# A raw piece of W moved ahead of the last context pieces, and tables for ScalarE and VectorE apart

## The chip, the cores and the metric

The kernel runs on all 8 cores of one Trainium2 chip, each with its own 256 of 2048 tokens and without any exchange between cores. The metric is the device time of the slowest core in microseconds. Three runs of the kernel before took 172.38, 172.95 and 173.19 us, median 172.95; the profile is of the run of 172.38 us.

## The reference

```
x = x + tanh(g_xattn) * fake_quant(layernorm(x)) @ fake_quant(ctx)      # per batch: 1024x2048 @ 2048x2048
h = layernorm(x)
logits = h @ router_W.T ; w = top-2 softmax weights over 8 experts
mid = (h @ lora_A) * w ; inc = mid @ lora_B * 2
x = x + tanh(g_ffn) * (h @ base_W.T + inc)                             # base_W is 2048x2048
```

fake_quant rounds to 256 levels, so that the first product can be done exactly in bf16. The second is done in f32 accuracy by splitting each operand into a high part and a low rest (hi*hi + lo*hi + hi*lo): three matmuls for each tile.

## The kernel before, in words

A core holds 256 tokens (M = 2 tiles of 128 rows). Its work has two stages.

**Context stage.** The 2048x2048 context comes in 16 pieces q = 0 to 15, four to each block c of 512 output columns, 1 MB each (`load_ctx`, L327). ACT turns a piece into uint16 (`ctx_to_u16`, L419), DVE clips and widens it to bf16 (`ctx_widen`, L558) and adds the pieces of a block up (`ctx_sum`), PE multiplies it (`unit_piece`, L847, 8 matmuls). At a block's end PE sums the columns (`col_sums`, L864; for the last piece `col_sums_end`, L872), DVE finishes x1, the input of the second stage (`x1_block`, `x1_last`, L595 and L587), PE transposes it (`transpose_x1`), and ACT and DVE split the transposed block into high and low (`h_hi`, `h_lo`).

**W stage.** base_W comes in 32 pieces i = 0 to 31 of 512 KB (`load_w`, L342). ACT makes the high part (`w_hi`, L427), DVE the low rest (`w_lo`, L649), PE does 12 matmuls (`three`, L877 to L879; the line is shared by all of W's products). Pieces 0 to 5 are *raw*: they multiply x1 before its mean is known, so they can run among the context pieces, one block of x1 behind. They have six buffers of their own (w_raw). All later pieces multiply the centred x1 and go through a ring of six buffers (w_ring) in the memory of the quantised context; they are named W6 to W31 here. Between the stages the last block of x1 is centred (`centre`, L614 on DVE), transposed (`transpose_centred`, L894) and split (`c_hi` L444 on ACT, `c_lo` L676 on DVE); W6 and W7 need that split. The other three blocks are centred on DVE and ACT (`shift` L620 and L623, `shift_hi` L450, `shift_lo` L628); W10 is the first piece that needs `shift_lo(0)`, and needs it before it starts.

**What sets the order.** Every engine runs a list that is written out by the loops below; tables of numbers at the top of the file say behind which context piece q or W piece i a step stands. All loads stand in one queue, SP's, in the order W_AFTER gives: raw piece i behind the load of context piece q. A load of context piece q waits until piece q-5 was converted. Behind the last context piece stand W6, then a wait until all 16 context pieces are converted (`cu_ready` at NC, L358), because the tile `ar_stage` (router and LoRA weights, L359) and the memory of the context stage overlap; then ar_stage, W7 to W11, lb_stage and the rest.

Of the kernel before, what the change touches and what calls it, by code (L numbers as in the profile page):

```python
# [24 lines left out]
NC = NB * CP  # L25
# [26 lines left out]
PIECES += [(n, p) for n in (2, 3) for p in range(WP)]  # L52


W_AFTER = {5: (0,), 9: (1,), 11: (2,), 12: (3,), 15: (4, 5)}

CONVERT_AT = {5: 0, 9: 1, 11: 2, 12: 3}

RAW_AT = {7: 0, 9: 1, 11: 2, 12: 3}


TRANSPOSE_AT = {4: 0, 9: 1, 12: 2}
SPLIT_AT = {6: 0, 10: 1, 13: 2}


LATE = 5

TURN_PE = 4

ROUTER_PE, MEAN_ROWS_PE, MID_PE, TERM_PE, LORA_PE = 15, 6, 21, 20, 23
AR_AT, NORM_AT, ROUTER_AT, MEAN_ROWS_AT, EXP_AT, WEIGHTS_AT, LB_AT, MID_AT = 14, 18, 19, 16, 21, 21, 22, 23
RAW_SUM_AT, SPLIT_SUM_AT, ADD_ROW_AT, OUT_AT = {15: 1, 16: 2, 17: 3, 19: 4, 21: 5}, 21, {18: 0, 19: 1}, 26

SHIFT_AT, SHIFT_HI_AT, SHIFT_LO_AT = {9: 0, 11: 1, 12: 2}, {11: 0, 12: 1, 14: 2}, {11: 0, 12: 1, 14: 2}

# [17 lines left out]
def build(nc, x, ctx, wt, ar, lb, scal, out):  # L96
    es = ExitStack()
    with es:
# [185 lines left out]
        def cols(n):  # L284
            return slice(n * NW, (n + 1) * NW)
# [4 lines left out]
        def tok(m):  # L290
            return slice(m * P, (m + 1) * P)
# [21 lines left out]
        def staged(i):  # L313

            if i < NRAW:
                return wraw[i], w_in[i], 16
            r = (i - NRAW + RING_FIRST) % RING
            return wring[r], w_in[NRAW + r], 16 * ((i - NRAW) // RING + 1)
# [4 lines left out]
        def _(sp):  # L323
            def load_ctx(q):
                if q >= CS:
                    sp.wait_ge(cu_ready, q - CS + 1)
                sp.dma_start(cst[q % CS][:, :, :].rearrange("p k n -> p (k n)"), ctx[q * P:(q + 1) * P, :])\  # L327
                    .then_inc(c_in[q % CS], 16)

            def load_w(i):  # L330
                if i >= NRAW + RING:
                    sp.wait_ge(wl_ready, i - RING + 1)
                elif i >= NRAW:

# [57 lines left out]
        def _(act):  # L392
# [29 lines left out]
            def w_hi(i):
                src, landed, count = staged(i)
                act.wait_ge(landed, count)
                if i >= HL:
                    act.wait_ge(w_used, i - HL + 1)
                act.activation(wh[i % HL][:, :], src[:, :], ACT.Copy).then_inc(wh_ready, 1)  # L427

            def h_hi(c):
                for m in range(M):  # L430
                    act.wait_ge(t_ready, M * c + m + 1)
                    act.activation(rh[:, PK * c:PK * (c + 1), tok(m)],
                                   acc[c % 2][:, m, :].rearrange("p (k t) -> p k t", t=P), ACT.Copy)\
                        .then_inc(rh_ready, 1)
# [12 lines left out]
            def shift_hi(c):  # L447
                part = slice(PK * c, PK * (c + 1))
                act.wait_ge(shifted, 2 * c + 2)
                act.activation(ch[:, part, :], cf[:, part, :], ACT.Copy).then_inc(ch_ready, 1)  # L450
# [7 lines left out]
            for q in range(NC):  # L458
                ctx_to_u16(q)
                if q in SPLIT_AT:  # L460
                    h_hi(SPLIT_AT[q])
                if q in CONVERT_AT:
                    w_hi(CONVERT_AT[q])
            for i in range(len(CONVERT_AT), NRAW + 1):
                w_hi(i)
            centre()
            c_hi()
            for i in range(NRAW + 1, NP):
                w_hi(i)
                if i in SHIFT_HI_AT:  # L470
                    shift_hi(SHIFT_HI_AT[i])
                if i in SQUARES_AT:
                    m = SQUARES_AT[i]
                    act.wait_ge(arl_ready, 1)
# [38 lines left out]
        def _(dve):  # L513
# [47 lines left out]
            def ctx_sum(q):  # L561
                c, p = q // CP, q % CP
                to = csum[c % 2][:, :, :]
                dve.wait_ge(c_conv, q + 1)
                if p == 1:
                    if c >= 2:
                        dve.wait_ge(col_done, c - 1)
                    dve.tensor_tensor(to, ctxq[:, (q - 1) % QS, :, :], ctxq[:, q % QS, :, :], ALU.add)\
                        .then_inc(csum_ready, 1)
                else:  # L570
                    dve.wait_ge(csum_ready, (CP - 1) * c + p - 1)
                    dve.tensor_tensor(to, to, ctxq[:, q % QS, :, :], ALU.add).then_inc(csum_ready, 1)  # L572

            def x1_block(c):
                dve.wait_ge(col_done, c + 1)
                blk = xg[:, :, cols(c)]
                dve.scalar_tensor_tensor(out=blk, in0=colp[c % 2][:, :].unsqueeze(1).to_broadcast([P, M, NW]),
                                         scalar=cd1, in1=blk, op0=ALU.mult, op1=ALU.add).then_inc(col_added, 1)
                dve.wait_ge(pe_unit, M * (CP * c + CP))
                dve.wait_ge(col_added, c + 1)  # L580
                for m in range(M):
                    x1_products(c, m)

            def x1_products(c, m):

                blk = xg[:, m, cols(c)]
                dve.scalar_tensor_tensor(out=blk, in0=acc[c % 2][:, m, :], scalar=cg, in1=blk, op0=ALU.mult,  # L587
                                         op1=ALU.add, accum_out=part1[:, m, c:c + 1]).then_inc(x1_ready, 1)
# [55 lines left out]
            def w_lo(i):  # L644
                src, _, _ = staged(i)
                dve.wait_ge(wh_ready, i + 1)
                if i >= HL:
                    dve.wait_ge(w_used, i - HL + 1)
                dve.tensor_tensor(wl[i % HL][:, :], src[:, :], wh[i % HL][:, :].bitcast(F32),  # L649
                                  ALU.subtract).then_inc(wl_ready, 1)  # L650
# [14 lines left out]
            def h_lo(c):  # L665
                part = slice(PK * c, PK * (c + 1))
                for m in range(M):
                    dve.wait_ge(rh_ready, M * c + m + 1)
                    dve.tensor_tensor(rl[:, part, tok(m)], acc[c % 2][:, m, :].rearrange("p (k t) -> p k t", t=P),
                                      rh[:, part, tok(m)].bitcast(F32), ALU.subtract).then_inc(rl_ready, 1)  # L670
# [79 lines left out]
            for q in range(NC):  # L750
                c, p = q // CP, q % CP
                if q > 0:
                    ctx_widen(q)
                if p and q < NC - 1:
                    ctx_sum(q)
                if q == 1:
                    row_terms()
                if c >= 1 and p == 0:
                    x1_block(c - 1)
                if q in SPLIT_AT:  # L760
                    h_lo(SPLIT_AT[q])
                if q in CONVERT_AT:
                    w_lo(CONVERT_AT[q])
            for i in range(len(CONVERT_AT), LATE):
                w_lo(i)
            x1_last()
            x1_mean()
            centre()
            for i in range(LATE, NRAW):
                w_lo(i)  # L770
# [55 lines left out]
        def _(pe):  # L826
# [141 lines left out]
            for q in range(NC):  # L968
# [8 lines left out]
                if p == CP - 1 and c < NB - 1:  # L977
                    col_sums(c, True)
                if q in TRANSPOSE_AT:
                    transpose_x1(TRANSPOSE_AT[q])  # L980
                if q in RAW_AT:
                    raw_piece(RAW_AT[q])
            for i in range(len(RAW_AT), NRAW):
                raw_piece(i)
                if i == TURN_PE:
                    transpose_centred()
# [67 lines left out]
```

## Time and profile before

| | |
|---|---|
| profiled execution | 172.38 us |
| span of its slowest core (core 2) | 170.7 us; the other cores 168.3 to 170.5 us |
| outside of the span | 1.7 us |
| PE busy | 146.2 us (86%) |
| DVE, ACT busy | 127.5 us, 93.8 us |
| HBM read | 37.82 MB |
| granted TensorE clock | 0.999 on core 2, full speed in every slice |

The engines are PE (TensorE), DVE (VectorE), ACT (ScalarE), and SP, whose queue issues the loads. An engine works through its list in order, so a row that names a wait is the place where the whole list stood still. What counts at any moment is the list that stands still last: a wait on an engine that has time to spare costs nothing. Times in the rows are microseconds from the span's start on core 2.

### The profile page before, as it was taken

Reading aid. Unit: us, or ns where it says so; the run is one execution under the profiler, and the core shown is the slowest. Engines: PE = TensorE matmul, PEld = TensorE weight load, DVE = VectorE, ACT = ScalarE, POOL = GpSimd, SP = SyncE. Lnnn points to the kernel's source line nnn. Section 1 sums busy time; section 2 is a strip of 40 time slices with the busy share of each in tenths; the row PEclk is TensorE's granted clock in tenths of the full one; section 3 lists DMA queues with packets and bytes.
Section 4 is the critical chain, followed back from the end, with each engine's and each line's share of the span. In section 5 each row is a group of like instructions: output and inputs, shape, how many; then the busy total and the mean of one; then the engine's idle time right before and its main releaser. Section 6 shows DMA issues by size and latency. Waiting matters only on the chain.

```text
span 170.7 us, 1985 instructions; the slowest of 8 cores (168.3 to 170.7 us)
## 1 busy us (share of the span) xinstructions
PE 146.2 (86%) x734; PEld 107.2 (63%) x734; DVE 127.5 (75%) x192; ACT 93.8 (55%) x83; POOL 1.7 (1%) x13
## 2 busy tenths in 40 slices
PE   0004399965999999999999999999999999999993
PEld 0003354322647566467887887898888887888883
DVE  2379988879787799599599999897887978940014
ACT  6016976677759668754663665979119582220000
POOL 4000000000000000000000000000000000000000
PEclk9999999999999999999999999999999999999999
DMA  4899999999999999689999965366232349220003
GB/s 109 176 303 340 359 321 357 346 342 324 365 344 343 348 324 337 253 241 262 319 326 325 342 192 230 135 237 158 89 152 98 123 165 387 87 97 0 4 0 123
DMA packets 9225, 40.04 MB, mean 235 GB/s; under 512 B 1152, under 2 KB 1408, under 8 KB 6912
## 3 DMA queue, kind: packets, MB, share of 16 engines
q1 hardware_dynamic: 9216, 39.92, 69.8%
q8 instruction: 6, 0.10, 0.2%
q14 instruction: 3, 0.02, 0.1%
HBM read 37.82 MB, written 2.10 MB: 234 GB/s over the span
## 4 chain that ended last, share of the span: by engine, by line
PE 61%; DMA 23%; DVE 7%; ACT 5%; issue 2%; SPq 0%; DVEq 0%; ACTq 0%
DMA ctx_stage<-in_ctx 18%; PE acc L877 9%; PE acc L878 9%; PE acc L879 9%; PE sums_psum L877 5%; PE sums_psum L878 5%; ACT ctx_u L419 5%; PE sums_psum L879 5%; DMA x_rows<-in_x 4%; PE aT_psum L877 4%; PE aT_psum L879 3%; PE aT_psum L878 3%; PE acc L954 3%; PE acc L847 3%; DVE bn_chunks_x L518 2%
## 5 line engine op out<-in xcount | busy, mean ns | idle before, releaser
L419 ACT ACTIVATE ctx_u<-ctx_stage,scalars,constants 128x2048 uint16<-128x2048 f32 x16 | 33.4, 2092 | 14.1 <-DMA ctx_stage<-in_ctx 14.0
L649 DVE TENSOR_TENSOR w_lo<-w_ring,w_hi 128x1024 fp32r<-128x1024 f32 x26 | 31.1, 1220 | 5.5 <-ACT w_hi L427 5.5
L427 ACT ACTIVATE w_hi<-w_ring 128x1024 fp32r<-128x1024 f32 x26 | 26.7, 1051 | 15.1 <-PE acc L879 7.6
L847 PE MATMUL acc<-ctx_quant,aT 128*128 128x512 bf16 x128 | 30.5, 387 | 3.6 <-DVE ctx_quant L558 3.4
L877 PE MATMUL acc<-w_hi,x1cT_hi 128*128 128x512 f32 x62 | 24.4, 393 | 0.0
L878 PE MATMUL acc<-w_lo,x1cT_hi 128*128 128x512 f32 x62 | 24.2, 390 | 0.0
L879 PE MATMUL acc<-w_hi,x1cT_lo 128*128 128x512 f32 x62 | 24.1, 389 | 0.0
L847 PEld LDWEIGHTS acc<-ctx_quant,aT 128*128 128x128 bf16 x128 | 11.9, 99 | 19.2 <-DVE ctx_quant L558 5.5
L835 PE MATMUL aT_psum<-identity_bf,a_rows 128*128 128x128 bf16 x32 | 3.9, 309 | 17.9 <-DVE a_rows L546 17.9
L558 DVE TENSOR_SCALAR ctx_quant<-ctx_u 128x2048 bf16<-128x2048 uint16 x16 | 11.0, 690 | 7.9 <-ACT ctx_u L419 7.7
L835 PEld LDWEIGHTS aT_psum<-identity_bf,a_rows 128*128 128x128 bf16 x32 | 3.1, 140 | 18.5 <-issue 13.8
L877 PEld LDWEIGHTS acc<-w_hi,x1cT_hi 128*128 128x128 f32 x62 | 11.6, 188 | 3.4 <-DVE w_lo L649 0.6
L877 PE MATMUL sums_psum<-w_hi,x1cT_hi 128*128 128x512 f32 (+1 forms) x36 | 13.7, 382 | 0.0
L879 PE MATMUL sums_psum<-w_hi,x1cT_lo 128*128 128x512 f32 (+1 forms) x36 | 13.6, 378 | 0.0
L878 PE MATMUL sums_psum<-w_lo,x1cT_hi 128*128 128x512 f32 (+1 forms) x36 | 13.6, 378 | 0.0
L879 PEld LDWEIGHTS acc<-w_hi,x1cT_lo 128*128 128x128 f32 x62 | 11.6, 188 | 2.5
L878 PEld LDWEIGHTS acc<-w_lo,x1cT_hi 128*128 128x128 f32 x62 | 11.6, 188 | 2.3
L717 DVE SCALAR_TENSOR_TENSOR x_rows<-acc,gate_rstd,x_rows 128x512 f32<-128x512 f32 x4 | 3.0, 751 | 13.3 <-PE acc L879 13.3
L877 PE MATMUL aT_psum<-w_hi,x1T_hi 128*128 128x512 f32 x24 | 10.3, 428 | 0.1
L879 PE MATMUL aT_psum<-w_hi,x1T_lo 128*128 128x512 f32 x24 | 9.4, 392 | 0.0
L878 PE MATMUL aT_psum<-w_lo,x1T_hi 128*128 128x512 f32 x24 | 9.4, 390 | 0.0
L572 DVE TENSOR_TENSOR ctx_sums<-ctx_sums,ctx_quant 128x2048 f16<-128x2048 f16 x7 | 8.6, 1226 | 0.2
(158 smaller groups left out, 229.6 us busy)
## 6 DMA issues: line engine op xcount, KB each, us to landing
ctx_stage<-in_ctx SPq DMA_DIRECT2D x16, 1024.0 KB, 15.7
w_ring<-in_wt SPq DMA_DIRECT2D x26, 512.0 KB, 5.3
w_raw<-in_wt SPq DMA_DIRECT2D x6, 512.0 KB, 16.9
x_rows<-in_x SPq DMA_DIRECT2D x4, 512.0 KB, 7.8
out<-x_rows SPq DMA_DIRECT2D x7, 256.0 KB, 2.5
ar_stage<-in_ar SPq DMA_DIRECT2D x1, 1088.0 KB, 7.4
lb_stage<-in_lb SPq DMA_DIRECT2D x1, 1024.0 KB, 12.3
out<-x_rows SPq DMA_DIRECT2D x2, 128.0 KB, 1.8
```

Of the source, the lines that this page charges most:

```text
L419: act.activation(ctxu[:, q % QS, :, :], cst[q % CS][:, :, :], ACT.Identity, scale=inv2, bias=z2).then_inc(cu_ready, 1)
L427: act.activation(wh[i % HL][:, :], src[:, :], ACT.Copy).then_inc(wh_ready, 1)
L518: link(dve.bn_stats(st[:, m, 6 * c:6 * c + 6], xg[:, m, cols(c)]), wait=False)
L558: dve.tensor_scalar(ctxq[:, q % QS, :, :], ctxu[:, q % QS, :, :], TOP, -MID, ALU.min, ALU.add)\
L572: dve.tensor_tensor(to, to, ctxq[:, q % QS, :, :], ALU.add).then_inc(csum_ready, 1)
L649: dve.tensor_tensor(wl[i % HL][:, :], src[:, :], wh[i % HL][:, :].bitcast(F32), ALU.subtract).then_inc(wl_ready, 1)
L835: ins = pe.transpose(tpa[:, k, :], anat[m][:, k * P:(k + 1) * P], idb[:, :])
L847: ins = pe.matmul(acc[c % 2][:, m, :], aT[:, k, tok(m)], ctxq[:, q % QS, kk, :], start=(k == 0), stop=(k == K - 1))
L877: pe.matmul(out_, lh_, rh_, start=first, stop=False)
L878: pe.matmul(out_, lh_, rl_, start=False, stop=False)
L879: return pe.matmul(out_, ll_, rh_, start=False, stop=final)
L954: pe.matmul(arp[m][:, 0:2 * AR], ch[:, k, tok(m)], arv[:, k, :, :].rearrange("p s n -> p (s n)"), start=(k == 0), stop=False, skip_group_c ...
```

## The change

Among the context pieces stand five raw pieces on PE (behind q = 6, 8, 9, 11, 13) where four stood (7, 9, 11, 12), and one behind the last context piece where two stood. The loads of the raw pieces move forward in SP's queue: all six now stand ahead of the last context piece. DVE and ACT, which shared the tables for `w_hi`/`w_lo` and `h_hi`/`h_lo`, have one each. Some context sums on DVE stand behind the splits instead of ahead of them. `transpose_centred` stands behind raw piece 5 instead of 4, the matmuls of the row means behind W7 instead of W6, and the shifts, the squares, the sums of the raw pieces and the mean's product each a piece or two later. The number and shape of all instructions is the same. The core of the diff:

```diff
-W_AFTER = {5: (0,), 9: (1,), 11: (2,), 12: (3,), 15: (4, 5)}
-CONVERT_AT = {5: 0, 9: 1, 11: 2, 12: 3}
-RAW_AT = {7: 0, 9: 1, 11: 2, 12: 3}
+W_AFTER = {3: (0,), 6: (1,), 9: (2,), 11: (3,), 12: (4,), 14: (5,)}
+CONVERT_LO_AT = {5: 0, 6: 1, 9: 2, 11: 3, 12: 4}
+CONVERT_AT = {4: 0, 6: 1, 9: 2, 11: 3, 12: 4}
+RAW_AT = {6: 0, 8: 1, 9: 2, 11: 3, 13: 4}
+SUMS_LAST = (6, 7, 8, 9, 10, 12, 13)
...
-TRANSPOSE_AT = {4: 0, 9: 1, 12: 2}
+TRANSPOSE_AT = {4: 0, 8: 1, 12: 2}
...
-LATE = 5
-TURN_PE = 4
+LATE = 6
+TURN_PE = 5
...
-SHIFT_AT, SHIFT_HI_AT, SHIFT_LO_AT = {9: 0, 11: 1, 12: 2}, {11: 0, 12: 1, 14: 2}, {11: 0, 12: 1, 14: 2}
-SQUARES_AT = {15: 0, 17: 1}
+SHIFT_AT, SHIFT_HI_AT, SHIFT_LO_AT = {10: 0, 11: 1, 12: 2}, {11: 0, 12: 1, 14: 2}, {11: 0, 12: 1, 13: 2}
+SQUARES_AT = {17: 0, 18: 1}
...
-                if p and q < NC - 1:
+                if p and q < NC - 1 and q not in SUMS_LAST:
                     ctx_sum(q)
...
-                if c >= 1 and p == 0:
-                    x1_block(c - 1)
-                if q in SPLIT_AT:
-                    h_lo(SPLIT_AT[q])
-                if q in CONVERT_AT:
-                    w_lo(CONVERT_AT[q])
+                if q in X1_AT:
+                    x1_block(X1_AT[q])
+                if q in SPLIT_LO_AT:
+                    h_lo(SPLIT_LO_AT[q])
+                if q in CONVERT_LO_AT:
+                    w_lo(CONVERT_LO_AT[q])
+                if p and q < NC - 1 and q in SUMS_LAST:
+                    ctx_sum(q)
```

SP's queue around the end of the context stage, before; ctx_stage0 to ctx_stage4 are the five buffers of context pieces (the last row of ctx_stage0 is piece 15), w_raw4 and w_raw5 the raw pieces 4 and 5, w_ring4 is W6:

```order
L327 DMA ctx_stage3_71<-in_ctx 128x2048
L327 DMA ctx_stage4_72<-in_ctx 128x2048
L327 DMA ctx_stage0_68<-in_ctx 128x2048
L342 DMA w_raw4_89<-in_wt 128x1024
L342 DMA w_raw5_90<-in_wt 128x1024
L342 DMA w_ring4_66<-in_wt 128x1024
L359 DMA ar_stage_76<-in_ar 128x2176
```

and the same place after the change:

```order
L348 DMA w_raw4_89<-in_wt 128x1024
L333 DMA ctx_stage3_71<-in_ctx 128x2048
L333 DMA ctx_stage4_72<-in_ctx 128x2048
L348 DMA w_raw5_90<-in_wt 128x1024
L333 DMA ctx_stage0_68<-in_ctx 128x2048
L348 DMA w_ring4_66<-in_wt 128x1024
L365 DMA ar_stage_76<-in_ar 128x2176
```

Two raw pieces that stood behind the last context piece stand ahead of it.

PE between the stages, before; w_hi_95 and w_lo_101 are raw piece 4, w_hi_96 and w_lo_102 raw piece 5 (each piece has four such groups of three, of which one is shown), x_rows_centred is `transpose_centred`:

```order
L877 MATMUL aT_psum<-w_hi_95,x1T_hi 128x512
L878 MATMUL aT_psum<-w_lo_101,x1T_hi 128x512
L879 MATMUL aT_psum<-w_hi_95,x1T_lo 128x512
L894 MATMUL acc<-identity_f_103,x_rows_centred 128x128 x8
L877 MATMUL aT_psum<-w_hi_96,x1T_hi 128x512
L878 MATMUL aT_psum<-w_lo_102,x1T_hi 128x512
L879 MATMUL aT_psum<-w_hi_96,x1T_lo 128x512
```

and after the change, where w_hi_91 and w_lo_97 are W6:

```order
L885 MATMUL aT_psum<-w_hi_96,x1T_hi 128x512
L886 MATMUL aT_psum<-w_lo_102,x1T_hi 128x512
L887 MATMUL aT_psum<-w_hi_96,x1T_lo 128x512
L902 MATMUL acc<-identity_f_103,x_rows_centred 128x128 x8
L885 MATMUL aT_psum<-w_hi_91,x1cT_hi 128x512
L886 MATMUL aT_psum<-w_lo_97,x1cT_hi 128x512
L887 MATMUL aT_psum<-w_hi_91,x1cT_lo 128x512
```

Behind the transposes stood a raw piece, which does not use their result; now W6 stands there, which does.

DVE at the first shift, before; w_lo1 to w_lo5 are the low parts of W7 to W11, x1cT_whole is the shift of block 0, x1cT_lo_74 with x1cT_whole_75 `shift_lo(0)`:

```order
L649 TENSOR_TENSOR w_lo3_100<-w_ring1_63,w_hi3_94 128x1024
L620 TENSOR_TENSOR x1cT_whole_75<-x1T_hi_78,sums_psum0 128x1024
L623 TENSOR_TENSOR x1cT_whole_75<-x1cT_whole_75,x1T_lo_79 128x1024
L649 TENSOR_TENSOR w_lo4_101<-w_ring2_64,w_hi4_95 128x1024
L649 TENSOR_TENSOR w_lo5_102<-w_ring3_65,w_hi5_96 128x1024
L628 TENSOR_TENSOR x1cT_lo_74<-x1cT_whole_75,x1cT_hi_73 128x1024
```

and after the change:

```order
L655 TENSOR_TENSOR w_lo3_100<-w_ring1_63,w_hi3_94 128x1024
L655 TENSOR_TENSOR w_lo4_101<-w_ring2_64,w_hi4_95 128x1024
L626 TENSOR_TENSOR x1cT_whole_75<-x1T_hi_78,sums_psum0 128x1024
L629 TENSOR_TENSOR x1cT_whole_75<-x1cT_whole_75,x1T_lo_79 128x1024
L655 TENSOR_TENSOR w_lo5_102<-w_ring3_65,w_hi5_96 128x1024
L634 TENSOR_TENSOR x1cT_lo_74<-x1cT_whole_75,x1cT_hi_73 128x1024
```

The low part of W10 stands ahead of the shift instead of behind it.

## Rows read from the trace of the kernel before

**Rows 1.** The page: DMA share in 40 slices, and DVE's low parts of W
```profile
DMA  4899999999999999689999965366232349220003
L649 DVE TENSOR_TENSOR w_lo<-w_ring,w_hi 128x1024 fp32r<-128x1024 f32 x26 | 31.1, 1220 | 5.5 <-ACT w_hi L427 5.5
```
**Rows 2.** Busy time of each engine in four stretches; columns in its head
```profile
core 2: us, PE busy (x) PEld busy (x) DVE busy (x) ACT busy (x) POOL busy (x), PEclk, DMA share, GB/s
8.00:70.00 62.00, 48.20 (x265) 27.62 (x266) 51.31 (x81) 42.39 (x31) 0.00 (x0) 1.00 0.99 340
44.00:168.00 124.00, 123.87 (x594) 95.81 (x592) 95.30 (x129) 67.04 (x63) 0.00 (x0) 1.00 0.62 213
70.00:73.60 3.60, 3.60 (x18) 1.55 (x17) 2.08 (x3) 3.09 (x4) 0.00 (x0) 1.00 0.35 136
73.60:84.30 10.70, 10.66 (x54) 8.46 (x52) 9.28 (x17) 5.00 (x7) 0.00 (x0) 1.00 0.97 292
```
**Rows 3.** Timeline of PE, early: start, duration, what, idle time before and its releaser
```profile
39.03 1.90 PE L847 MATMUL acc<-ctx_quant,aT 128*128 128x512 bf16 x8 [2.28 <-DVE ctx_quant L558]
42.09 1.25 PE L847 MATMUL acc<-ctx_quant,aT 128*128 128x512 bf16 x5 [1.16 <-DVE ctx_quant L558]
```
**Rows 4.** Timeline of ACT from the last context piece to W10
```profile
68.88 2.09 ACT L419 ACTIVATE ctx_u<-ctx_stage,scalars,constants 128x2048 uint16<-128x2048 f32 x1 [1.17 <-DMA ctx_stage<-in_ctx]
...
72.36 1.06 ACT L427 ACTIVATE w_hi<-w_raw 128x1024 fp32r<-128x1024 f32 x1 [0.18 <-DMA w_raw<-in_wt]
73.60 1.06 ACT L427 ACTIVATE w_hi<-w_ring 128x1024 fp32r<-128x1024 f32 x1 [0.18 <-DMA w_ring<-in_wt]
...
80.73 1.06 ACT L427 ACTIVATE w_hi<-w_ring 128x1024 fp32r<-128x1024 f32 x1 [1.88 <-DMA w_ring<-in_wt]
...
84.29 1.06 ACT L427 ACTIVATE w_hi<-w_ring 128x1024 fp32r<-128x1024 f32 x1 [0.90 <-DMA w_ring<-in_wt]
85.87 1.06 ACT L427 ACTIVATE w_hi<-w_ring 128x1024 fp32r<-128x1024 f32 x1 [0.52 <-DMA w_ring<-in_wt]
```
**Rows 5.** Timeline of SP's queue between the stages
```profile
71.00 0.33 SPq L359 DMA_DIRECT2D ar_stage<-in_ar  x1
```
**Rows 6.** Timeline of PE from the last context piece to W10
```profile
71.75 1.04 PE L872 MATMUL sums_psum<-ctx_quant,ones_f 128*128 128x512 bf16 x4
...
77.12 1.04 PE L894 MATMUL acc<-identity_f,x_rows_centred 128*128 128x128 f32 x8
78.20 0.50 PE L877 MATMUL aT_psum<-w_hi,x1T_hi 128*128 128x512 f32 x1
...
81.03 0.39 PE L877 MATMUL aT_psum<-w_hi,x1cT_hi 128*128 128x512 f32 x1
...
84.12 0.48 PE L877 MATMUL aT_psum<-w_hi,x1cT_hi 128*128 128x512 f32 x1
...
86.94 0.39 PE L877 MATMUL acc<-w_hi,x1cT_hi 128*128 128x512 f32 x1
...
89.66 0.39 PE L877 MATMUL acc<-w_hi,x1cT_hi 128*128 128x512 f32 x1
...
92.55 0.47 PE L877 MATMUL acc<-w_hi,x1cT_hi 128*128 128x512 f32 x1
```
**Rows 7.** Timeline of DVE from the split of the last block to W10
```profile
79.60 1.28 DVE L676 TENSOR_TENSOR x1cT_lo<-acc,x1cT_hi 128x512 fp32r<-128x512 f32 x2
...
86.53 1.21 DVE L620 TENSOR_TENSOR x1cT_whole<-x1T_hi,sums_psum 128x1024 f32<-128x1024 f32 x1
...
88.92 2.35 DVE L649 TENSOR_TENSOR w_lo<-w_ring,w_hi 128x1024 fp32r<-128x1024 f32 x2
91.19 1.22 DVE L628 TENSOR_TENSOR x1cT_lo<-x1cT_whole,x1cT_hi 128x1024 fp32r<-128x1024 f32 x1
```
**Rows 8.** Timelines of DVE and of PE's weight loads at W15
```profile
105.20 1.22 DVE L649 TENSOR_TENSOR w_lo<-w_ring,w_hi 128x1024 fp32r<-128x1024 f32 x1
...
106.47 0.19 PEld L877 LDWEIGHTS acc<-w_hi,x1cT_hi 128*128 128x128 f32 x1 [0.43 <-DVE w_lo L649]
```

More of the change, by code:

```diff
@@ L52 @@
 PIECES += [(n, p) for n in (2, 3) for p in range(WP)]
-W_AFTER = {5: (0,), 9: (1,), 11: (2,), 12: (3,), 15: (4, 5)}
-CONVERT_AT = {5: 0, 9: 1, 11: 2, 12: 3}
-RAW_AT = {7: 0, 9: 1, 11: 2, 12: 3}
-TRANSPOSE_AT = {4: 0, 9: 1, 12: 2}
-SPLIT_AT = {6: 0, 10: 1, 13: 2}
-LATE = 5
-TURN_PE = 4
-ROUTER_PE, MEAN_ROWS_PE, MID_PE, TERM_PE, LORA_PE = 15, 6, 21, 20, 23
+W_AFTER = {3: (0,), 6: (1,), 9: (2,), 11: (3,), 12: (4,), 14: (5,)}
[3 more added lines that the diff above has]
+SUMS_LAST = (6, 7, 8, 9, 10, 12, 13)
+X1_AT = {4: 0, 8: 1, 12: 2}
+TRANSPOSE_AT = {4: 0, 8: 1, 12: 2}
+SPLIT_LO_AT = {6: 0, 8: 1, 13: 2}
+SPLIT_AT = {6: 0, 8: 1, 13: 2}
+LATE = 6
+TURN_PE = 5
+ROUTER_PE, MEAN_ROWS_PE, MID_PE, TERM_PE, LORA_PE = 15, 7, 21, 21, 23
 AR_AT, NORM_AT, ROUTER_AT, MEAN_ROWS_AT, EXP_AT, WEIGHTS_AT, LB_AT, MID_AT = 14, 18, 19, 16, 21, 21, 22, 23
-RAW_SUM_AT, SPLIT_SUM_AT, ADD_ROW_AT, OUT_AT = {15: 1, 16: 2, 17: 3, 19: 4, 21: 5}, 21, {18: 0, 19: 1}, 26
-SHIFT_AT, SHIFT_HI_AT, SHIFT_LO_AT = {9: 0, 11: 1, 12: 2}, {11: 0, 12: 1, 14: 2}, {11: 0, 12: 1, 14: 2}
-SQUARES_AT = {15: 0, 17: 1}
+RAW_SUM_AT, SPLIT_SUM_AT, ADD_ROW_AT, OUT_AT = {16: 1, 17: 2, 18: 3, 19: 4, 22: 5}, 23, {18: 0, 20: 1}, 26
+SHIFT_AT, SHIFT_HI_AT, SHIFT_LO_AT = {10: 0, 11: 1, 12: 2}, {11: 0, 12: 1, 14: 2}, {11: 0, 12: 1, 13: 2}
+SQUARES_AT = {17: 0, 18: 1}
 HALVES = [(1, 0), (0, 1)]
```

## The prediction, made before the changed kernel ran

> **What bounds the kernel now.** I read the slices first, then stretches, then the timelines of the engines that meet between the two stages. The slices show the DMA engines full for the first 68 us and again from 77 to 98 us [rows 1]. The stretch table makes that exact: from 8 to 70 us the DMA share is 0.99 at 340 GB/s, while PE is busy for 48.20 of 62 us, so the context stage goes at the speed of the loads. From 44 to 168 us PE is busy for 123.87 of 124 us: behind that point every microsecond of PE counts, and so does every wait that is put into its list [rows 2]. PE's idle time that could be filled lies earlier, 2.28 + 1.16 = 3.44 us ahead of two context pieces [rows 3]. The reader is to see two limits that touch: the loads up to the last context piece, PE behind it.
>
> Between the stages they hand over. ACT starts on the last context piece at 68.88 us, the moment its load lands (1.17 us of idle time end there); the raw pieces behind it land at about 71.1 and 72.36, W6 at 73.60 [rows 4]. The load of ar_stage is issued at 71.00 [rows 5], that is 2.12 us behind ACT's start, with its conversion done. From 70 to 73.6 us the DMA share is 0.35, so the engines run dry there although a load was issued [rows 2]. W7 lands at 80.73, W9 at 84.29, W10 at 85.87, each converted at once: ACT waits for each of them [rows 4]. DVE then starts on shift(0) at 86.53 and ends shift_lo(0) at 91.19 + 1.22 = 92.41 [rows 7]; PE starts W10 at 92.55 [rows 6], whereas W8 and W9 were 2.72 us apart, so W10 would have started at 89.66 + 2.72 = 92.38. From there DVE has no pause up to the low part of W15, which ends at 106.42, and PE waited 0.43 us for it [rows 8]. So one chain runs from the landing of the last context piece through ar_stage, W9 and DVE's shifts to PE at W10 and W15, and in the profile before it is late by 0.2 us at most: it has no slack at all.
>
> **The change part by part, and the sum** (times of the profiled execution, 172.38 us, which is the fastest of three; their median is 172.95).
>
> *Loads.* Raw pieces 4 and 5 go ahead of the last context piece. The bytes up to the last of the three are the same, so that the context piece now lands where raw piece 5 landed: 72.36 - 68.88 = 3.48 us later. That is the upper end. The lower end is twice the shortest distance of two landings, 2 x (73.60 - 72.36) = 2.48 [rows 4]. At the rate of the stage, 2 x 0.524 MB at 340 GB/s are 3.08 [rows 2]. I take 3.3, between the last two of equal bytes. The other raw pieces move earlier by one context piece or two and delay those pieces by half a load each; PE has its 3.44 us of idle time there and the fifth raw piece to fill it with, so I cost them at nothing. The cover: PE came to the last piece's sums at 71.75 with no wait [rows 6]; with the fifth piece (2.83, below) and no more idle time than before it comes there at 74.6, and the piece is widened at 71.75 + 3.3 = 75.05. If PE lost more than these 0.45 us on the way, the excess would be late next, at W6.
>
> *PE's list.* One raw piece leaves the tail: 81.03 - 78.20 = 2.83 us [rows 6]. Against it stand the 3.3 us, and a new wait: with `transpose_centred` behind raw piece 5, W6 stands right behind the transposes and needs `c_lo`. Queued behind W6 on PE is all that is left. DVE's list up to `c_lo` shifts by 3.3 and loses one low part of 1.22 [rows 1]: 79.60 + 3.3 - 1.22 = 81.7, its first half (0.64) done at 82.3 [rows 7]. W6 starts at 82.3 in place of 81.03, +1.3.
>
> *The train behind ar_stage.* Its issue waits for all 16 conversions, so it goes at 74.3 in place of 71.00, and W7 to W11 stand behind it in SP's queue. Nothing else is in the queue by then but W6. I move the train as a whole by 3.3: W7 at 84.0, W9 at 87.6, W10 at 89.2 [rows 4]. W7 is then split on ACT and DVE (1.06 + 1.22) by 86.4, so PE starts it +2.3 (84.12 before [rows 6]).
>
> *The shifts.* The low part of W10 now stands ahead of shift(0) on DVE. It starts when ACT has W10's high part: 85.87 + 3.3 + 1.06 = 90.2. The set from there to the low part of W15 holds the same instructions as before, which took from 86.53 to 106.42 without a pause, 19.9 us [rows 7, 8]. It ends at 110.1, and W15 starts at 110.2 in place of 106.47: +3.7. At W10 the same count gives 90.2 + 1.2 + 2.4 + 1.15 + 1.2 = 96.2, +3.6. PE alone would be at W10 at 86.4 + 2.75 + 0.45 (the row means, now behind W7) + 2 x 2.72 = 95.0, so the chain and not PE decides. Bounds with 2.48 and 3.48: +2.9 and +3.9.
>
> *The rest.* Squares, sums of raw pieces and the mean's product stand later, behind W15; PE has the router's products there, and up to 168 us it waited for next to nothing [rows 2]. I cost them at nothing; if `wsuml` came late for the mean's product, up to 1 us.
>
> Sum: 172.38 + 3.7 = **176.1 us**, 2.1% slower; 2.1% on the median would be 176.7.
>
> The Trainium skill (Perfetto Trace Analysis, Optimization Strategy) says that a kernel with regimes of different bounds may gain by interleaving them. The rows show both regimes, loads first and PE later, so by that rule alone the fifth piece would pay; it is the rival "interleaving pays" below. The same skill (HBM Reference, Specifications) gives about 358 GB/s for a core whose neighbour streams too, and about 425 for one alone. The 340 GB/s fit the first; an estimate of the train at 425 would bring W9 some microseconds earlier, which is the next rival's direction.
>
> **The rivals.**
>
> *The train recovers.* From its issue to W9's landing the train took 84.29 - 71.00 = 13.3 us for 1088 + 3 x 512 KB = 2.69 MB, part of it at 292 GB/s [rows 2]. At 340 GB/s it would take 7.9, and with the 73.6 - 71.0 = 2.6 us in which the engines lay mostly dry behind the issue [rows 2, 5] 10.5: W9 would land at 84.8, before the forecast by 2.8 us, and the chain through DVE would no longer decide (it needs 2.4). Then only W6's +1.3 is left: 173.7. For it: the loads had room. Against it: the rate was what it was with the same eight cores asking, and they will ask together again.
>
> *Interleaving pays* (the other side). If the last context piece kept its time, PE would fill its 3.44 us with the fifth piece, and the tail would lose 2.83 us against about 1.2 of the new wait at W6: 170.8, faster. It decides from the point where the context piece is late by less than 1.5 us. Against it: a share of 0.99 leaves no room for 1.05 MB in 3 us [rows 2].
>
> *It cancels.* PE's loss is 3.3 - 2.83 = 0.5 if neither `c_lo` nor the train shows: 172.9. Against it: DVE's and SP's lists name both waits.
>
> *More waits early.* `h_hi(1)` now stands ahead of context piece 9 on ACT and waits for transposes behind unit 8. If PE came late by more than the 1.3 us that the chain leaves it, and the shifts by the same, I count up to 1.9 more: 178.0.
>
> **How the numbers follow.** Forecast 0.60 (its own range 175.1 to 177.0), train recovers 0.16, interleaving pays 0.08, it cancels 0.08, more waits 0.08. A measurement of this kernel can tell about 0.5%, 0.9 us, from no change. Slower by more: 0.60 + 0.08 + most of the 0.16 (173.7 against 173.2 or 173.8, as one takes the profiled run or the median): 0.81. Within: 0.11. Faster: 0.08. The range of 8 in 10 takes the forecast whole and most of the train's case: 173.3 to 177.6.
>
> **What would show it.** In the profile after: ACT starts the last context piece at 71.4 to 72.4; ar_stage is issued some 2.1 us later, behind a dry stretch of the DMA engines of more than 3 us; PE waits 1 to 2 us ahead of W6 for `c_lo`, again ahead of W7 for its low part, and ahead of W10 for `shift_lo(0)`; PE's two gaps of 2.28 and 1.16 us are not there in that form. Wrong: the context piece at under 70.5, or W9 landing under 85, or W15 on PE before 107.

## The result, and the profile of the changed kernel

The changed kernel is slower: its ratio to the kernel before is **1.0227, 95% interval 1.0187 to 1.0268**, and a second time, in a later round of runs, 1.0271 (1.0233 to 1.0309). The profiled execution took 176.43 us against 172.38, that is +4.05; the forecast was 176.1. The median of all its runs, 182.34 us, is not used: six of the twelve were disturbed ones of 186 to 188 us, with a granted clock of about 0.9 on some cores, where the kernel before had none in twelve, and the ratio leaves them out.

The row of the page that answers to [rows 1], the DMA share in 40 slices:

```profile
DMA  4999999999999999568999956686174355230003
```

And the stretches of core 4, the slowest, that answer to [rows 2], their bounds moved with the work; columns as there:

```profile
73.50:77.50 4.00, 4.00 (x19) 1.67 (x18) 2.85 (x4) 2.75 (x3) 0.00 (x0) 1.00 0.16 44
77.50:90.00 12.50, 10.68 (x52) 8.47 (x51) 9.04 (x16) 5.74 (x7) 0.00 (x0) 1.00 1.00 301
44.00:171.50 127.50, 123.23 (x589) 94.10 (x589) 95.00 (x129) 67.47 (x62) 0.00 (x0) 1.00 0.61 206
```

Two numbers carry the case. The dry stretch of the DMA engines between the stages has become four microseconds at a share of 0.16. And PE, which in the kernel before stood idle for 0.13 us between 44 and 168 [rows 2], now stands idle for 127.50 - 123.23 = 4.27 us between 44 and 171.5. The two stretches do not hold quite the same work (594 matmuls before, 589 now), so this is not yet the loss: 0.51 + 0.64 = 1.15 us of it are waits ahead of 56 us, which belong beside those that PE had ahead of 44 in the kernel before. The other 3.0 us stand behind the context stage.

Where they are is read from PE's timeline of core 4. Ahead of 56 us it answers to [rows 3]; below, to [rows 6] and [rows 8]:

```profile
32.22 1.90 PE L855 MATMUL acc<-ctx_quant,aT 128*128 128x512 bf16 x8 [0.76 <-DVE ctx_quant L564]
36.26 1.90 PE L855 MATMUL acc<-ctx_quant,aT 128*128 128x512 bf16 x8 [0.65 <-DVE ctx_quant L564]
39.51 1.90 PE L855 MATMUL acc<-ctx_quant,aT 128*128 128x512 bf16 x8 [1.36 <-DVE ctx_quant L564]
48.99 1.33 PE L894 MATMUL acc<-identity_f,x_rows 128*128 128x128 f32 x8 [0.51 <-DVE x_rows L593]
53.72 1.90 PE L855 MATMUL acc<-ctx_quant,aT 128*128 128x512 bf16 x8 [0.64 <-DVE ctx_quant L564]
75.14 1.04 PE L880 MATMUL sums_psum<-ctx_quant,ones_f 128*128 128x512 bf16 x4
80.48 1.03 PE L902 MATMUL acc<-identity_f,x_rows_centred 128*128 128x128 f32 x8
82.58 0.47 PE L885 MATMUL aT_psum<-w_hi,x1cT_hi 128*128 128x512 f32 x1 [1.07 <-DVE x1cT_lo L682]
86.35 0.50 PE L885 MATMUL aT_psum<-w_hi,x1cT_hi 128*128 128x512 f32 x1 [0.76 <-DVE w_lo L655]
...
96.46 0.47 PE L885 MATMUL acc<-w_hi,x1cT_hi 128*128 128x512 f32 x1 [1.19 <-DVE x1cT_lo L634]
110.46 0.19 PEld L885 LDWEIGHTS acc<-w_hi,x1cT_hi 128*128 128x128 f32 x1 [0.51 <-DVE w_lo L655]
```

W6 waits 1.07 us for `c_lo`, W7 0.76 for its low part, W10 1.19 for `shift_lo(0)`: 3.0 us in three places. The early waits did not go away with the fifth raw piece: 0.76 + 0.65 + 1.36 + 0.51 + 0.64 = 3.92 us, where they were 3.44 [rows 3] and 0.25 ahead of a block's transposes, 3.69 in all. The row of the kernel before (core 2) for the latter:

```profile
33.48 1.33 PE L886 MATMUL acc<-identity_f,x_rows 128*128 128x128 f32 x8 [0.25 <-DVE x_rows L587]
```

What W7 and W10 wait for is the chain of [rows 4, 5, 7]. First ACT, then SP's queue, then DVE, core 4:

```profile
72.27 2.10 ACT L425 ACTIVATE ctx_u<-ctx_stage,scalars,constants 128x2048 uint16<-128x2048 f32 x1 [1.50 <-DMA ctx_stage<-in_ctx]
...
83.97 1.06 ACT L433 ACTIVATE w_hi<-w_ring 128x1024 fp32r<-128x1024 f32 x1 [1.77 <-DMA w_ring<-in_wt]
...
87.42 1.06 ACT L433 ACTIVATE w_hi<-w_ring 128x1024 fp32r<-128x1024 f32 x1 [0.49 <-DMA w_ring<-in_wt]
89.25 1.06 ACT L433 ACTIVATE w_hi<-w_ring 128x1024 fp32r<-128x1024 f32 x1 [0.78 <-DMA w_ring<-in_wt]
```
```profile
74.39 0.33 SPq L365 DMA_DIRECT2D ar_stage<-in_ar  x1
```
```profile
90.34 1.22 DVE L655 TENSOR_TENSOR w_lo<-w_ring,w_hi 128x1024 fp32r<-128x1024 f32 x1 [0.61 <-ACT w_hi L433]
...
95.09 1.23 DVE L634 TENSOR_TENSOR x1cT_lo<-x1cT_whole,x1cT_hi 128x1024 fp32r<-128x1024 f32 x1
...
109.19 2.35 DVE L655 TENSOR_TENSOR w_lo<-w_ring,w_hi 128x1024 fp32r<-128x1024 f32 x2
```

The last context piece is 3.39 us later (68.88 before), ar_stage goes 3.39 later (71.00), W7 lands 3.24 later, W9 3.13, W10 3.38; the DVE set starts at 90.34 and ends with W15's low part, the first of the two in the last row, at 109.19 + 1.22 = 110.41.

One thing no single core shows. The view of the cores gives two groups of spans in the changed kernel, 170.9 to 171.5 and 173.9 to 174.6 us, where before they lay between 168.3 and 170.7:

```profile
core 2: 170.9 us, clock 1.000
...
core 4: 174.6 us, clock 1.000
core 5: 171.5 us, clock 1.000
```

On core 2 ar_stage was issued at 72.66 us and W9 had landed by 82.81, 10.15 us later; on core 4 it took from 74.39 to 87.39, 13.0 us. So on cores 2, 5 and 6 the train did recover, and W10 waited for nothing there; on the other five it did not, and the slowest core is the metric.

The kernel before had both kinds too: from the issue of ar_stage to ACT's start on W9 it took 10.2 and 11.0 us on cores 4 and 6, and 12.0 to 13.3 on the other six, among them core 2, from which the forecast was worked out. Which kind a core is goes with its neighbour by number (0 and 1, 2 and 3, 4 and 5, 6 and 7; each core's times run from its own start). In all four pairs, before and after, the core that issued ar_stage first has the shorter train. From 73.5 to 77.5 us core 5's DMA engines moved 308 GB/s and those of core 4, which issued 1.33 us later, 44. The same holds in all eight pairs of two executions further below, the changed kernel again and the one with shift(0) first (10.0 to 11.5 us against 12.1 to 14.2), and in 9 of the 12 pairs of the three others that keep ar_stage's wait. No run sets the order of a pair on purpose, so it is not shown that the order is the cause.

### The profile page after: what moved, and what is told of

Read it like the earlier page. It is cut to its first block, busy times and chain, and to the rows that moved or that the text cites. A ratio compares the mean times of both kernels' runs of the same rounds, so it can differ in the third digit from the quotient of the medians.

```text
span 174.6 us, 1985 instructions; the slowest of 8 cores (170.9 to 174.6 us)
## 1 busy us (share of the span) xinstructions
PE 147.2 (84%) x734; PEld 107.3 (61%) x734; DVE 127.6 (73%) x192; ACT 93.7 (54%) x83; POOL 1.7 (1%) x13
## 4 chain that ended last, share of the span: by engine, by line
PE 49%; DMA 28%; DVE 8%; issue 6%; ACT 4%; SPq 3%; DVEq 0%; ACTq 0%
DMA ctx_stage<-in_ctx 21%; DMA w_ring<-in_wt 7%; PE acc L855 6%; PE acc L885 5%; PE acc L886 5%; PE acc L887 5%; PE sums_psum L885 5%; PE sums_psum L886 5%; PE sums_psum L887 5%; ACT ctx_u L425 4%; DVE w_lo L655 3%; PE acc L962 3%; PE aT_psum L886 2%; PE aT_psum L887 2%; PE aT_psum L885 2%
## 5 line engine op out<-in xcount | busy, mean ns | idle before, releaser
L855 PE MATMUL acc<-ctx_quant,aT 128*128 128x512 bf16 x128 | 31.3, 392 | 3.5 <-DVE ctx_quant L564 3.5
L723 DVE SCALAR_TENSOR_TENSOR x_rows<-acc,gate_rstd,x_rows 128x512 f32<-128x512 f32 x4 | 3.0, 751 | 13.3 <-PE acc L887 13.3
```

The costliest lines, as they stand in the source:

```text
L723: dve.scalar_tensor_tensor(out=blk, in0=bank(n, m), scalar=gr[:, m:m + 1], in1=blk, op0=ALU.mult, op1=ALU.add).then_inc(c_added, 1)
L855: ins = pe.matmul(acc[c % 2][:, m, :], aT[:, k, tok(m)], ctxq[:, q % QS, kk, :], start=(k == 0), stop=(k == K - 1))
```

## The experiments

The theory: the loads moved ahead make the last context piece late, ar_stage waits for it in SP's queue, and the train (the loads of ar_stage and of W7 to W11 behind it) then decides through DVE's shifts. The rivals: the new waits on PE (`c_lo`), or PE's own list with five pieces early, decide; or the loads alone do, by the late context piece, whatever is behind it. Ratios are to the kernel before on the same chip, with 95% intervals; 0.1% is 0.17 us. Times differ from chip to chip (the median of the kernel before was 173.0 to 174.9 us beside all runs but the last two), so a time is compared with one of the same chip or as a ratio.

### ar_stage one conversion earlier, in the changed kernel

```diff
-            sp.wait_ge(cu_ready, NC)
+            sp.wait_ge(cu_ready, NC - 1)
```

> The changed kernel with ar_stage's wait lowered by one conversion (15 in place of 16): it overlaps a buffer that context piece 14 used last, so its load no longer stands behind the late sixteenth piece. Theory (the train of loads behind ar_stage decides): ar_stage is issued some 2 us earlier than the 74.39 us of the changed kernel, W7, W9 and W10 land about that much earlier, the stretch in which the DMA engines run dry shortens, and DVE's set up to the low part of W15 and with it W15 on PE move forward by 2 us or a little more, until PE alone paces W10 and W15: about 173.5 to 174.5, that is -2 to -2.8 us against the changed kernel. Rival (the late last context piece and a full PE decide, the train only fits beside it): W7 and W9 land earlier but W6 stays at 82.6 us and what follows on PE with it, less than 0.5 us gained: 176 or more.

Measured: 1.0063 (1.0024 to 1.0103), that is 1.6% or 2.8 us given back of the 2.27% (2.1% of 2.71, by the changed kernel's second ratio). From SP's queue, ACT and PE of the slowest core, 4:

```profile
71.92 0.33 SPq L365 DMA_DIRECT2D ar_stage<-in_ar  x1
```
```profile
73.95 2.10 ACT L425 ACTIVATE ctx_u<-ctx_stage,scalars,constants 128x2048 uint16<-128x2048 f32 x1 [2.05 <-DMA ctx_stage<-in_ctx]
...
83.81 3.90 ACT L433 ACTIVATE w_hi<-w_ring 128x1024 fp32r<-128x1024 f32 x4
```
```profile
76.83 1.04 PE L880 MATMUL sums_psum<-ctx_quant,ones_f 128*128 128x512 bf16 x4 [0.52 <-DVE ctx_quant L564]
...
84.31 0.47 PE L885 MATMUL aT_psum<-w_hi,x1cT_hi 128*128 128x512 f32 x1 [1.07 <-DVE x1cT_lo L682]
```

The context piece is as late as ever on this chip, but ar_stage now goes ahead of it, and ACT converts W7 to W10 in one go without a wait for a transfer. No wait is left on PE behind W6. What remains of the loss, 0.63% or 1.1 us, is the size of W6's wait for `c_lo`, 1.07 us; PE also waits 0.52 us at the last sums here, so that the one is the other is not shown. This is the rival of the forecast named "the train recovers", brought about on purpose: it was priced at +1.3.

### The same edit in the kernel before, twice

> The kernel before with the same edit alone (ar_stage waits for 15 conversions in place of 16). The theory says that before, the chain ar_stage, W9, shifts, W10 was late by only 0.2 us and the low part of W15 by 0.43 us, with PE full otherwise: the train arrives about 2 us earlier and PE cannot use it, 0 to -0.4 us, 172.6 to 173.2. The rival (the train has more behind it than those two waits) says -1 us or more.

Measured: 0.9954 (0.9933 to 0.9975). And once more, on another chip:

> The kernel before with ar_stage's wait at 15 conversions once more, beside the version with the four raw pieces earlier. If its first result holds, the ratio to the kernel before is 0.993 to 0.998, and PE shows no wait of more than 0.2 us between 50 and 168 us.

Measured: 0.9961 (0.9940 to 0.9981). The edit that gives 1.6% behind the change gives 0.4 to 0.5% without it: the train had little to give before, as [rows 6, 8] said, and much after. It gave more than I expected, though (0.7 to 0.8 us, not 0 to 0.4; the rival asked for 1 or more), and the second profile had one wait of 0.48 us, at 65.76, where I expected none over 0.2. Why the gain is the larger one is not settled. The stretch of the handover in the second run (core 4; columns as in [rows 2]) has PE busy throughout:

```profile
70.00:90.00 20.00, 20.00 (x97) 14.70 (x96) 18.46 (x26) 12.56 (x13) 0.00 (x0) 1.00 1.01 322
```

and the DMA row of its page has lost the dry slices:

```profile
DMA  4899999999999999999999734566061458220003
```

This one edit, without the change, is the only version of the study whose interval lies under 1, both times; the version for the best of both, further below, can't be told from it.

### The order of the loads alone

```diff
-W_AFTER = {5: (0,), 9: (1,), 11: (2,), 12: (3,), 15: (4, 5)}
+W_AFTER = {3: (0,), 6: (1,), 9: (2,), 11: (3,), 12: (4,), 14: (5,)}
```

> The kernel before with the new order of the loads alone (W_AFTER of the changed kernel; every other table as before, so PE still works off two raw pieces behind the context pieces). Theory: the last context piece is converted at 72.2 us in place of 68.88, as in the changed kernel; PE, full from 44 us on, loses nearly all of these 3.4 us at the last sums, since both raw pieces are now ahead of it in the loads but behind it in PE's list: +3.0 to +3.5 against the kernel before, 176 to 176.7. Rival (the later low parts, transposes and shifts of the changed kernel make its loss, not the loads): the raw pieces that lie ready let PE catch up, within 0.5 us of the kernel before.

Measured: 1.0160 (1.0123 to 1.0196), +2.8 us. ACT and PE of core 3, the slowest:

```profile
74.18 2.09 ACT L419 ACTIVATE ctx_u<-ctx_stage,scalars,constants 128x2048 uint16<-128x2048 f32 x1 [2.67 <-DMA ctx_stage<-in_ctx]
```
```profile
77.06 1.04 PE L872 MATMUL sums_psum<-ctx_quant,ones_f 128*128 128x512 bf16 x4 [1.90 <-DVE ctx_quant L558]
...
98.15 0.47 PE L877 MATMUL acc<-w_hi,x1cT_hi 128*128 128x512 f32 x1 [0.52 <-DVE x1cT_lo L628]
```

On the same chip, with the loads as before (the experiment above), the piece was converted at 71.03: the loads alone make it 3.15 us late (3.2 by the medians of the eight cores, 70.5 and 73.7). Here PE itself waits for it, 1.90 us, since it has only four raw pieces to work off by then. The rival, that two pieces lying ready let PE catch up, falls.

### The loads and ar_stage's edit together, without the other tables

Both edits above, in the kernel before, and beside it the kernel before unedited:

> The kernel before with the new order of the loads and ar_stage's wait at 15 conversions; all other tables as before. With the order of the loads alone the ratio was 1.016, and the trace showed PE waiting 1.90 us for the last context piece and 0.52 us ahead of W10. Theory: with four raw pieces ahead of the last sums PE runs dry before the late context piece comes, and two raw pieces behind it cover the train, so that taking ar_stage forward gives back only the wait ahead of W10: ratio 1.011 to 1.015. Rival (the train is the loss here as in the changed kernel): ratio 1.000 to 1.006.

> The kernel before unedited, profiled on the same chip as the run beside it. Every theory: ratio 1.00, the last context piece converted at 67 to 70 us, PE without a wait of more than 0.5 us between 50 and 168 us.

Measured: 1.0161 (1.0112 to 1.0210) and 1.0027 (0.9991 to 1.0062). On this chip less clock was granted over much of the W stage, to the kernel before too, whose median was 178.3 us. Its stretches (core 2) show it, in the column behind POOL's:

```profile
78.00:108.00 30.00, 30.00 (x124) 25.04 (x123) 27.20 (x25) 18.32 (x19) 0.00 (x0) 0.85 0.84 282
108.00:173.00 65.00, 65.00 (x301) 55.25 (x300) 38.70 (x61) 25.09 (x26) 0.00 (x0) 0.91 0.33 110
```

The ratio is that of the loads alone on their chip, so ar_stage's edit showed no gain, where it gave back 1.6% in the changed kernel. The rival (1.000 to 1.006) falls. Whether it gives back the 0.1 to 0.5% of the theory can't be told here: the interval holds both, and on this chip the unedited kernel too shows no wait ahead of W10. PE of core 2 waits for the context piece again, as without the edit:

```profile
75.31 1.04 PE L872 MATMUL sums_psum<-ctx_quant,ones_f 128*128 128x512 bf16 x4 [1.14 <-DVE ctx_quant L558]
```

So the late context piece costs in two ways, and which one ends last depends on PE's list. With four raw pieces early PE waits for the piece itself, and the train is covered by the two pieces behind. With five early PE fills that time, and the train decides.

### The changed kernel again, and raw piece 5 loaded behind the last context piece

> The changed kernel unedited once more, as the level for the runs beside it. Every theory expects what it gave before: 1.019 to 1.027 of the kernel before, the last context piece 3.1 to 3.5 us later than before, 0.7 to 1.2 us waited on PE ahead of W6, ahead of W7 and ahead of W10.

Measured: 1.0271 (1.0233 to 1.0309). Its slowest core waits 1.07 us ahead of W6, nothing ahead of W7, 1.98 ahead of W10, and 0.66 at the last sums: how the loss is split between the places varies, its size little. The edit of the loads:

```diff
-W_AFTER = {3: (0,), 6: (1,), 9: (2,), 11: (3,), 12: (4,), 14: (5,)}
+W_AFTER = {3: (0,), 6: (1,), 9: (2,), 11: (3,), 12: (4,), 15: (5,)}
```

> The changed kernel with raw piece 5 loaded behind the last context piece instead of ahead of it. Theory: the last context piece lands half of the delay earlier (about 70.6 us in place of 72.27), ar_stage is issued 1.6 us earlier, W9, the shifts, W10 and W15 follow by as much: -1.4 to -1.7 us against the changed kernel, about 175 in place of 176.4 to 177. Rival (the waits on PE ahead of W6 and W7, or the five raw pieces on PE, decide whatever the loads do): under 0.5 us gained.

Measured: 1.0180 (1.0131 to 1.0229), 0.8 us less than the changed kernel's first ratio and 1.6 less than its second; its interval overlaps with that of the first. The theory asked for 1.4 to 1.7 us and the rival for under 0.5, so the ratios leave it open. ACT and PE of core 7, the slowest, and the stretches of that core:

```profile
72.42 2.10 ACT L425 ACTIVATE ctx_u<-ctx_stage,scalars,constants 128x2048 uint16<-128x2048 f32 x1 [0.74 <-DMA ctx_stage<-in_ctx]
```
```profile
97.34 0.76 PE L885 MATMUL acc<-w_hi,x1cT_hi 128*128 128x512 f32 x1 [2.19 <-DVE x1cT_lo L634]
97.90 0.63 PE L886 MATMUL acc<-w_lo,x1cT_hi 128*128 128x512 f32 x1
```
```profile
90.00:97.00 7.00, 5.15 (x23) 3.94 (x21) 6.11 (x6) 4.13 (x4) 0.00 (x0) 1.00 0.99 331
97.00:102.00 5.00, 4.66 (x14) 3.75 (x15) 4.97 (x6) 2.38 (x3) 0.00 (x0) 0.66 1.01 306
```

The context piece is 1.53 us earlier than in the first experiment, on the same chip (73.95), and 1.1 us earlier by the medians of the eight cores; I expected some 1.6. In this execution the gain is taken back: after the wait of 2.19 us the granted clock is 0.66 from 97 to 102 us, 0.51 from 97.3 to 100.4: the matmuls start at the lower of the two levels (1.2 and 2.4 GHz) with 0.63 us each in place of 0.39, and W10 takes 4.59 us in place of 3.0.

### Both edits of the loads, in the changed kernel

> The changed kernel with both edits of the loads: ar_stage's wait at 15 conversions, and raw piece 5 behind the last context piece. Theory: with ar_stage early the train decides no longer; the last context piece, 1.5 us earlier than with the first edit alone, saves PE its wait of 0.52 us at the last sums and no more, since PE comes there full: -0.5 us against the first edit alone, ratio to the kernel before 1.002 to 1.005. If the two savings simply added (2.8 and 0.8 us), it would be 0.3 us or more faster than before, ratio 0.998 or less.

Measured: 1.0087 (1.0053 to 1.0122), no better than the first edit alone (1.0063) and above the 1.002 to 1.005 that I expected. The savings do not add (0.998 or less is out). PE comes to the last sums without a wait (core 2), so the context piece decides nothing any more, and W6 still waits its 1.07 us:

```profile
75.78 1.03 PE L880 MATMUL sums_psum<-ctx_quant,ones_f 128*128 128x512 bf16 x4
```

### shift(0) ahead of the low part of W10 again

```diff
-SHIFT_AT, ... = {10: 0, 11: 1, 12: 2}, ...
+SHIFT_AT, ... = {9: 0, 11: 1, 12: 2}, ...
-ROUTER_PE, MEAN_ROWS_PE, ... = 15, 7, ...
+ROUTER_PE, MEAN_ROWS_PE, ... = 15, 6, ...
```

> The changed kernel with shift(0) put ahead of the low part of W10 on DVE again (SHIFT_AT 9 in place of 10, as in the kernel before) and the row means behind W6 on PE (MEAN_ROWS_PE 6 in place of 7). Theory (DVE's row of work up to the low part of W15 decides the tail, and starts when W10's high part is there): with shift(0) first it starts at the end of W9's low part, 89.73 in place of 90.34 us, so W10 and W15 on PE come 0.6 us earlier: -0.5 to -0.7 us against the changed kernel. Rival (the late loads pace W10 by themselves, or PE's waits ahead of W6 and W7 do): within 0.2 us of the changed kernel.

Measured: 1.0173 (1.0136 to 1.0209) beside the changed kernel's 1.0271 on the same chip: -1.7 us, more than twice the expected. Beside the changed kernel's first ratio, 1.0227, it would be -0.9 us, and those intervals overlap. PE and DVE of core 1, the slowest:

```profile
96.22 0.47 PE L885 MATMUL acc<-w_hi,x1cT_hi 128*128 128x512 f32 x1 [1.21 <-DVE x1cT_lo L634]
```
```profile
90.19 1.22 DVE L626 TENSOR_TENSOR x1cT_whole<-x1T_hi,sums_psum 128x1024 f32<-128x1024 f32 x1
```

From W9's landing (87.93) to W10 on PE it takes 8.3 us; in the changed kernel on this chip 9.2 (88.20 to 97.37). Behind W9 the shift can start without W10, so the time between the two landings is no longer in the chain. That is 0.9 us; the rest of the 1.7 is not accounted for in these two profiles. The edit also moves the row means on PE (0.45 us of work) back behind W6, so the two moves are not told apart. Beside the second ratio the rival (within 0.2 us) falls, which fits DVE's row of work deciding in the changed kernel.

### A version for the best of both

ar_stage's edit, raw piece 5 behind, shift(0) ahead, block 1's splits back at context piece 10, and:

```diff
-RAW_AT = {6: 0, 8: 1, 9: 2, 11: 3, 13: 4}
+RAW_AT = {6: 0, 8: 1, 10: 2, 11: 3, 13: 4}
-TRANSPOSE_AT = {4: 0, 8: 1, 12: 2}
+TRANSPOSE_AT = {4: 0, 9: 1, 12: 2}
...
                 if i == TURN_PE:
                     transpose_centred()
+                    mean_rows()
```

> A version for the best of both: the changed kernel with ar_stage's wait at 15 conversions, raw piece 5 loaded behind the last context piece, shift(0) ahead of the low part of W10, block 1's transposes and splits back at context pieces 9 and 10, the third raw piece of PE behind context piece 10, and the row means on PE between transpose_centred and W6, as cover for part of the wait for c_lo. By the theory: the last context piece is late by one raw piece only (1.6 us) and PE, which has one raw piece fewer behind it (2.83), meets it with its idle time early on partly filled; W6's wait of 1.07 shrinks to about 0.6, the train no longer decides: -0.3 to -0.7 us against the kernel before, ratio 0.996 to 0.998. Rival (the fifth piece costs as much early as it saves late): +0.3 us or more.

Measured: 0.9970 (0.9937 to 1.0004), as expected in size, but not to be told from the kernel before, and not better than ar_stage's edit alone. PE and DVE of core 2:

```profile
79.87 1.03 PE L902 MATMUL acc<-identity_f,x_rows_centred 128*128 128x128 f32 x8
...
81.98 0.47 PE L885 MATMUL aT_psum<-w_hi,x1cT_hi 128*128 128x512 f32 x1 [0.62 <-DVE x1cT_lo L682]
```
```profile
81.14 1.29 DVE L682 TENSOR_TENSOR x1cT_lo<-acc,x1cT_hi 128x512 fp32r<-128x512 f32 x2 [0.34 <-ACT x1cT_hi L450]
```

W6's wait fell by the 0.45 us of the row means that now lie in it, and by nothing else: from the start of the transposes to W6 it is 81.98 - 79.87 = 2.11 us, and 82.58 - 80.48 = 2.10 in the changed kernel. DVE stood idle for 0.34 us ahead of `c_lo`, waiting for ACT. So this wait is the way from the transposes over ACT and DVE back to PE, whatever else stands in DVE's list.

### The four raw pieces earlier, without a fifth

ar_stage's edit in the kernel before, and on top of it, with `CONVERT_AT` moved alike:

```diff
-W_AFTER = {5: (0,), 9: (1,), 11: (2,), 12: (3,), 15: (4, 5)}
+W_AFTER = {3: (0,), 6: (1,), 9: (2,), 11: (3,), 15: (4, 5)}
-RAW_AT = {7: 0, 9: 1, 11: 2, 12: 3}
+RAW_AT = {6: 0, 8: 1, 10: 2, 12: 3}
```

> The kernel before with ar_stage's wait at 15 conversions, and its four raw pieces among the context pieces taken earlier: loads behind context pieces 3, 6, 9 and 11 (before: 5, 9, 11, 12), converted and used on PE behind 6, 8, 10 and 12 (before: 7, 9, 11, 12). The bytes ahead of the last context piece are those of the kernel before, so it keeps its time. Theory: the second raw piece fills part of PE's idle time ahead of the context pieces near 40 us (3.44 us in the kernel before), nothing is late behind: -0.3 to -0.8 us against the same edit of ar_stage alone, ratio to the kernel before 0.991 to 0.994. Rival (each raw load takes 1.5 us from the context pieces behind it, so that the idle time only moves): the same as ar_stage's edit alone, 0.995 to 0.996.

Measured: 1.0009 (0.9988 to 1.0030), where ar_stage's edit alone gave 0.9961 on the same chip. My theory falls; the rival is nearer. PE of core 1, the slowest, ahead of the context pieces:

```profile
32.88 1.90 PE L847 MATMUL acc<-ctx_quant,aT 128*128 128x512 bf16 x8 [1.78 <-DVE ctx_quant L558]
36.45 1.90 PE L847 MATMUL acc<-ctx_quant,aT 128*128 128x512 bf16 x8 [0.19 <-DVE ctx_quant L558]
39.45 1.90 PE L847 MATMUL acc<-ctx_quant,aT 128*128 128x512 bf16 x8 [1.10 <-DVE ctx_quant L558]
62.41 1.90 PE L847 MATMUL acc<-ctx_quant,aT 128*128 128x512 bf16 x8 [0.90 <-DVE ctx_quant L558]
```

These four waits are 3.97 us. With the transposes' waits (0.15 and 0.16) PE loses 4.28 us from 30 to 70 us, and 4.51 in the profile of ar_stage's edit alone, at other places. The idle time moved rather than went. Why it ended 0.5% slower than its neighbour is not settled: the two profiled spans are both 170.9 us.

## Why the prediction was right, and where it missed, point by point

- **Loads, +3.3 us.** Right: +3.39 for the last context piece between the slowest cores, +3.4 by the medians of the eight (68.3 and 71.7); +3.15 by the order of the loads alone.
- **The early part, at nothing.** Wrong by half a microsecond, which did no harm. I gave PE 0.45 us of slack at the last sums, with its idle time no more than before. It came at 75.14, 0.56 later than 71.75 + 2.83; 0.23 of that are longer waits (3.92 in place of 3.69 us), the rest is not accounted for. The piece was widened at 75.08, so the cover I named was used up. Raw piece 1 moved ahead of three context pieces, too, not of one or two as I wrote.
- **W6, +1.3.** It was +1.55, and the reason I gave was not the one that counts. I read `c_lo` from DVE's list, shifted by 3.3 and shortened by one low part. The wait was 1.06 to 1.07 us on all eight cores of the changed kernel, and in every experiment on it but the version for the best of both, however the loads lay; it is the way from the transposes over ACT. In the changed kernel's core 4 DVE's list and ACT's half were ready together, at about 81.7; the 0.34 us that DVE waits for ACT in that version tell them apart. The kernel before hid it under the 2.83 us of raw piece 5.
- **The train, +3.3.** Right on the slowest cores: +3.24, +3.13, +3.38 for W7, W9 and W10. On three cores of the same execution it did not hold: there the train took about 10.2 to 10.5 us from issue to W9, which is what I had worked out for the rival "the train recovers". I gave that rival 0.16 as if all cores went one way; the metric takes the slowest, and that made the forecast safer than my chances said, which is luck. What I set against it, that the rate had been what it was with the same eight cores asking, was not so on cores 4 and 6 of the kernel before; the rows showed core 2 alone.
- **The shifts, +3.6 at W10 and +3.7 at W15.** +3.91 and +3.99. The set took from 90.34 to 110.41, 20.1 us where I had 19.9; the start was late by 0.1. That the chain and not PE decides is shown by the first experiment (2.8 us back); the shift's fits it. The 0.43 us that I called PE's wait at W15 in the kernel before are idle time of its weight loads [rows 8]; all of PE's idle time from 44 to 168 is 0.13 us [rows 2].
- **The rest, at nothing.** Right: from W15 on PE to the end it is 174.6 - 110.46 = 64.1 us, and was 64.2 before.
- **The sum.** +3.7 against +4.05 in the profiled executions; 2.1% against 2.27%. The shortfall of 0.3 is the set on DVE and its start.

Of the rivals, "interleaving pays" is out: it needed the context piece to be late by under 1.5 us. The Trainium skill (Perfetto Trace Analysis, Optimization Strategy) says that a kernel whose regimes have different bounds may gain by interleaving them; the runs here do not bear that out for this step. The fifth piece among the context pieces cost 2.27% with its load ahead of the last of them, and the best version that has it (0.9970) is no faster than ar_stage's edit without it (0.9954 and 0.9961). "It cancels" and "more waits early" did not come about in that form.

## What to carry to other kernels

When work is pulled into a stage that is bound by its loads, its own load delays the last transfer of that stage, and the price is read at whatever is queued behind that transfer: find the wait in the DMA queue (here one for 16 conversions where 15 do) before anything is moved. Taking that wait forward by one was worth 0.4 to 0.5% alone and 1.6% behind the change. Before a rival is priced, its row is to be read on every core: two of the eight already had the short train that the forecast gave a small chance. And a list that has no pause hides its chains: a wait of 1.07 us that nothing in the kernel before showed was there as soon as the work that lay over it was gone.

## What the runs showed of the hardware

- The same train of loads, in one execution of the same program, took 10.15 us on core 2 and 13.0 on core 4. In all 16 neighbour pairs of four executions the core that issued ar_stage first had the shorter one.
- After PE had waited 2.19 us at W10 (raw piece 5 behind), the granted clock was 0.66 over the next 5 us, which cost 1.6 us; after 1.19 us (changed kernel) and 1.98 us (the same again) W10 took its 3.0 us. The length of the wait alone does not order them: after 2.28 us early in the kernel before [rows 3] the clock stayed, while the kernel before on the last chip ran its context piece at 2.53 us in place of 1.90 after 2.24 us, with a granted clock of 0.72 from 38.9 to 41.5:

```profile
38.92 2.53 PE L847 MATMUL acc<-ctx_quant,aT 128*128 128x512 bf16 x8 [2.24 <-DVE ctx_quant L558]
```

- Chips differ by more than the change: the kernel before took 173.0 us on one and 178.3 on another, where the clock granted behind 78 us was 0.85 and 0.91.
